# Conditioning attention: q and k split into bf16 parts in turned form and placed by DMA, LayerNorm halves added by GpSimd

## The diff under test

q, kept by token, is turned whole by four f32 transposes (`turn_q`); k of x is projected directly in its turned form (weights as the stationary side). The three bf16 parts are made on the turned 128 by 512 tiles: high by ScalarE, rest and middle by VectorE, low by GpSimd. The columns of Wq and Wk are reordered in the setup, so that one partition of a part holds (dimension, head pair) and a DMA of 128 KB can put a part at one of the six places in `cQT` or `cKT`: 12 such DMAs per sequence and one for the mask row, all from SyncE's queue, each group behind the part that it reads. `packs`, the 64 bf16 transposes per sequence and their copies out of PSUM are gone. SyncE's list has the placing, and its loop is unrolled. The f-side k goes into `qk_c`, and the own-key product is one GpSimd instruction instead of two. In the LayerNorm, GpSimd adds the two halves first (`xsum`, `hsum`), and mean and variance are one matmul each instead of two. All four engines have a new merged list (PE's is shown in part; VectorE's, ScalarE's and GpSimd's are replaced in the same way).

```diff
-CONDITION = ([("rows", 0)] + [("project", (t, c)) for t in range(TILES) for c in range(3)]
-             + [("own_key", t) for t in range(TILES)] + [("pack", t) for t in range(TILES)]
-             + [("pack_low", t) for t in range(TILES)] + [("turn_pack", (t, s, g)) for t in range(TILES) for s in range(2) for g in range(2)]
+CONDITION = ([("rows", 0), ("project", 0), ("part", 1), ("project", 1), ("project", 2), ("turn_q", 0), ("part", 0),
+              ("project", 3), ("project", 4), ("own_key", 0)]
              + head_steps() + [("mix", n) for n in range(3)])
...
 ORDER = dict(
...
+        def by_dim(ap):
+            return ap.rearrange("p (j b d) -> p b d j", j=CH // 2, b=2)
+        def in_order(ap):
+            return ap.rearrange("p (b d j) -> p b d j", j=CH // 2, b=2)
...
+        qk_c = front.take(TILES * 2 * D).rearrange("p (t c) -> p t c", t=TILES)
+        rest = front.take(2 * KD * N).rearrange("p (s c) -> p s c", s=2)
+        prod = front.take(TILES * D).rearrange("p (t c) -> p t c", t=TILES)
+        parts = front.take(2 * PARTS * KD * N // 2).bitcast(BF16).rearrange("p (s a c) -> p s a c", s=2, a=PARTS)
...
+            def place(to, placed, made, s, part, seq, terms):
+                sp.wait_ge(S[made], upto(seq, made, PER[made]))
+                for m in terms:
+                    sp.dma_start(to[m * CDH:(m + 1) * CDH, :, :], parts[:, s, part, :]).then_inc(S[placed], 16)
+            def place_parts(seq):
+                if seq > 0:
+                    sp.wait_ge(S["c_turned"], upto(seq, "c_turned", 0))
+                sp.dma_start(cKT[PACK - 1:PACK, :, :], key_mask[seq:seq + 1, :].rearrange("p (a t) -> p a t", a=1)
+                             .broadcast_to([1, CH, N])).then_inc(S["ck_placed"], 16)
+                place(cKT, "ck_placed", "key_high", 1, 0, seq, (0, 1, 5))
+                place(cKT, "ck_placed", "key_mid", 1, 1, seq, (2, 3))
+                place(cQT, "cq_placed", "query_high", 0, 0, seq, (0, 2, 4))
+                place(cKT, "ck_placed", "key_low", 1, 2, seq, (4,))
+                place(cQT, "cq_placed", "query_mid", 0, 1, seq, (1, 3))
+                place(cQT, "cq_placed", "query_low", 0, 2, seq, (5,))
...
+            sp.wait_ge(setup_done, 1)
+            for i in range(seqs + LAGS):
                 if i < seqs - 1:
-                    load_residual(i + 1)
+                    next_rows(i)
+                if i < seqs:
+                    place_parts(i)
+                    load_maxima(i)
+                if i >= LAGS:
+                    store(i - LAGS)
+                    if i < seqs + LAGS - 1:
+                        load_residual(i - LAGS + 1)
...
-                    nc.gpsimd.tensor_tensor(prod[:, n, :], qk_c[:, n, 0:D], kf_c[:, n, :],
+                    pool.wait_ge(S["biased"], upto(seq, "biased", 2))
+                    nc.gpsimd.tensor_tensor(prod[:, :, :], qk_c[:, :, 0:D], qk_c[:, :, D:2 * D],
                                             ALU.mult).then_inc(S["self_product"], 1)
                 if name == "split":
...
+                if name == "part":
+                    mid, low = (("query_mid", "query_low"), ("key_mid", "key_low"))[n]
+                    pool.wait_ge(S[mid], upto(seq, mid, 1))
+                    nc.gpsimd.tensor_tensor(parts[:, n, 2, :], rest[:, n, :], parts[:, n, 1, :],
+                                            ALU.subtract).then_inc(S[low], 1)
             def layer(seq, name, n):
-                if name != "rotate":
+                if name == "finish":
                     return
                 l, t = n[0:2]
-                pool.wait_ge(SL[l]["floored"], upto(seq, "floored", t + 1))
-                nc.gpsimd.tensor_tensor(inv[:, l, t, :], ssq_f[:, l, t, :],
-                                        minus_half[:, :], ALU.pow).then_inc(SL[l]["inv_norm"], 1)
+                if name == "rotate":
+                    pool.wait_ge(SL[l]["floored"], upto(seq, "floored", t + 1))
+                    nc.gpsimd.tensor_tensor(inv[:, l, t, :], ssq_f[:, l, t, :],
+                                            minus_half[:, :], ALU.pow).then_inc(SL[l]["inv_norm"], 1)
+                elif name == "mean":
+                    both = shifted(X_attn[l])
+                    pool.wait_ge(SL[l]["x_attn"], upto(seq, "x_attn", KD))
+                    was = previous(l, seq)
+                    if was:
+                        pool.wait_ge(SL[was[0]]["normed"], upto(was[1], "normed", 1))
+                    nc.gpsimd.tensor_tensor(xsum, both[:, 0, :], both[:, 1, :], ALU.add).then_inc(SL[l]["x_added"], 1)
+                elif name == "variance":
+                    pool.wait_ge(SL[l]["dev_squared"], upto(seq, "dev_squared", 1))
+                    nc.gpsimd.tensor_tensor(hsum, hsq[:, 0, :], hsq[:, 1, :], ALU.add).then_inc(SL[l]["dev_added"], 1)
...
+                elif name == "part" and n == 1:
+                    act.wait_ge(S["projected"], upto(seq, "projected", 1))
+                    for b in range(KD):
+                        nc.scalar.activation(parts[:, 1, 0, b * N:(b + 1) * N], ps[:, C0, b * N:(b + 1) * N], ACT.Identity,
+                                             bias=key_bias[:, b:b + 1]).then_inc(S["key_high"], 1)
+                elif name == "part":
+                    act.wait_ge(S["query_turned"], upto(seq, "query_turned", 1))
+                    nc.scalar.activation(parts[:, 0, 0, :], ps[:, C0 + 1, :], ACT.Copy).then_inc(S["query_high"], 1)
...
-                    t, c = n
-                    if t == 0:
+                    if n == 0:
                         pe.wait_ge(S["in_copied_dve"], upto(seq, "in_copied_dve", 1))
                         pe.wait_ge(S["in_copied_act"], upto(seq, "in_copied_act", 1))
...
+                        for b in range(KD):
+                            for k in range(KD):
+                                last = mm(ps[:, C0, b * N:(b + 1) * N], cw_s[:, k, D + b * P:D + (b + 1) * P],
+                                          in_T[:, 0, k, :], start=(k == 0), stop=(k == KD - 1))
+                    elif n < 3:
+                        t = n - 1
+                        if n == 2:
+                            pe.wait_ge(S["key_rest"], upto(seq, "key_rest", KD))
+                        for k in range(KD):
+                            last = mm(ps[:, C0 + n % 2, :], in_T[:, 1, k, t * P:(t + 1) * P],
+                                      cw_s[:, k, 0:2 * D], start=(k == 0), stop=(k == KD - 1))
+                    else:
+                        s = n - 3
+                        if s == 0:
+                            pe.wait_ge(S["biased"], upto(seq, "biased", 2))
+                        else:
+                            pe.wait_ge(S["query_rest"], upto(seq, "query_rest", 1))
+                        for t in range(TILES):
+                            for k in range(KD):
+                                last = mm(ps[:, C0 + s, t * D:(t + 1) * D], in_T[:, s, k, t * P:(t + 1) * P],
+                                          cw_s[:, k, 2 * D:3 * D], start=(k == 0), stop=(k == KD - 1))
                     last.then_inc(S["projected"], 1)
...
+                elif name == "turn_q":
+                    pe.wait_ge(S["biased"], upto(seq, "biased", 2))
+                    for b in range(KD):
+                        for t in range(TILES):
+                            last = nc.tensor.transpose(ps[:, C0 + 1, b * N + t * P:b * N + (t + 1) * P],
+                                                       qk_c[:, t, b * P:(b + 1) * P], ident)
+                    last.then_inc(S["query_turned"], 1)
                 elif name == "score":
                     u = n
                     if u == 0:
-                        pe.wait_ge(S["cq_ready"], upto(seq, "cq_ready", 2 * TILES))
-                        pe.wait_ge(S["ck_ready"], upto(seq, "ck_ready", 2 * TILES))
+                        pe.wait_ge(S["cq_placed"], upto(seq, "cq_placed", PER["cq_placed"]))
+                        pe.wait_ge(S["ck_placed"], upto(seq, "ck_placed", PER["ck_placed"]))
+                    if u < 2:
+                        pe.wait_ge(S["biased"], upto(seq, "biased", 3 + u))
...
-                    pe.wait_ge(SL[l]["x_attn"], upto(seq, "x_attn", KD))
                     was = previous(l, seq)
                     if was and was[0] == 0:
                         pe.wait_ge(SL[0]["x_ffn"], upto(was[1], "x_ffn", KD))
                     elif was:
                         pe.wait_ge(S["out_ready"], upto(was[1], "out_ready", 1))
-                    for k in range(KD):
-                        last = mm(ps[:, N0, 0:N], mean_w[:, :], shifted(X_attn[l])[:, k, :],
-                                  start=(k == 0), stop=(k == KD - 1))
-                    last.then_inc(SL[l]["mean"], 1)
+                    pe.wait_ge(SL[l]["x_added"], upto(seq, "x_added", 1))
+                    mm(ps[:, N0, 0:N], mean_w[:, :], xsum, start=True, stop=True).then_inc(SL[l]["mean"], 1)
                 elif name == "variance":
```

(153 more changed lines are left out.)

95 lines of the change are left out of this document (12 added, 83 removed).

## What the kernel has to compute

```python
query = seq2 + b_self                                   # seq2 = fside, seq1 = x
q = (query @ Wq + bq)                                   # 16 heads of 16
k = (concatenate([seq1 + b_prev, seq2 + b_self], 1) @ Wk + bk)
v = (concatenate([seq1, seq2], 1) @ Wv + bv)
score_prev = einsum('bhqd,bhkd->bhqk', q, k[:, :, :l1]) * SCALE      # masked by seq_len1
score_self = (q * k[:, :, l1:]).sum(-1, keepdims=True) * SCALE
weights = softmax(concatenate([score_prev, score_self], -1))
attn = einsum(weights[..., :-1], v[:, :, :l1]) + weights[..., -1:] * v[:, :, l1:]
cond = attn @ Wo + bo
# twice: x = x + local_attention(shift_token(x)) @ wo
h = shift_token(x)
mu = h.mean(-1, keepdims=True); var = h.var(-1, keepdims=True)
h = (h - mu) / jnp.sqrt(var + 1e-05) * lg + lb
# x = x + (a * gelu(g)) @ w2 + b2, with a, g = split(h @ w1 + b1)
```

## The kernel as it stood

| what | before |
|---|---|
| time, median of 3 runs (lowest to highest) | 3978.5 us (3974.77 to 3979.97) |
| the profiled execution's own time | 3978.39 us |
| its span | 3976.5 us |
| TensorE matmul busy | 3792.9 us, 95%, 22372 instructions |
| VectorE busy | 2785.0 us, 70% |
| ScalarE busy | 2342.7 us, 59% |
| GpSimd busy | 785.9 us, 20% |
| mean granted clock of TensorE | 0.978 of full speed |
| DMA: the hardware queue's share of 16 engines | 3.6%, 48096 packets |

### Its profile

How to read it: one execution, slowest core, us unless ns; L and a number is a source line. 1 busy time by engine, 2 the same in 40 slices (tenths; PEclk the granted TensorE clock), 3 DMA queues, 4 the chain that set the end, 5 groups by cost and what they waited for, 6 DMA issues and landing times.

```text
span 3976.5 us, 63340 instructions
## 1 busy us (share of the span) xinstructions
PE 3792.9 (95%) x22372; PEld 2553.4 (64%) x22372; DVE 2785.0 (70%) x7663; ACT 2342.7 (59%) x5248; POOL 785.9 (20%) x976
## 2 busy tenths in 40 slices
PE   6799999999999999999999999999999999999977
PEld 3556666666666666666666666666666666666655
DVE  3567777777777777777767777777777777777653
ACT  2356566656566655656665656665656665665643
POOL 1121222122222212122112122212122221212100
PEclk6799999999999999999999999999999999999998
DMA  3000000000000000000000000000000000000000
GB/s 120 6 6 6 12 12 12 12 7 7 12 12 12 12 12 6 6 12 12 12 12 7 6 12 12 12 12 7 7 12 12 12 12 12 4 9 7 7 6 8
DMA packets 48402, 48.89 MB, mean 12 GB/s; under 512 B 8716, under 2 KB 46816, under 8 KB 48096
## 3 DMA queue, kind: packets, MB, share of 16 engines
q1 hardware_dynamic: 48096, 44.87, 3.6%
HBM read 35.69 MB, written 8.39 MB: 11 GB/s over the span
## 4 chain that ended last, share of the span: by engine, by line
PE 74%; DVE 15%; ACT 4%; POOL 3%; issue 3%; DMA 0%; SPq 0%; POOLq 0%; DVEq 0%; ACTq 0%
PE ps L976 13%; PE ps L871 9%; PE ps L989 8%; PE ps L885 6%; PE ps L729 4%; PE ps L938 4%; PE ps L918 3%; PE ps L927 3%; PE ps L947 3%; POOL inv L544 3%; PE ps L758 3%; PE ps L786 3%; PE ps L905 2%; PE ps L776 2%; PE ps L811 2%
## 5 line engine op out<-in xcount | busy, mean ns | idle before, releaser
L976 PE MATMUL ps<-feed_area,w_s 128*128 128x256 f32 x2560 | 595.3, 384 | 7.4 <-DVE feed_area L1257 6.3
L544 POOL TENSOR_TENSOR inv<-ssq_f,minus_half 128x16 f32<-128x16 f32 x128 | 419.0, 3273 | 860.7 <-DVE ssq_f L1193 860.7
L642 ACT ACTIVATE attn_area<-attn_area,f_nb,inv 128x128 f32<-128x128 f32 (+1 forms) x1024 | 546.1, 538 | 20.7 <-DVE f_nb L1221 19.9
L976 PEld LDWEIGHTS ps<-feed_area,w_s 128*128 128x128 f32 x2560 | 479.1, 192 | 93.1 <-issue 16.8
L1130 DVE TENSOR_REDUCE c_mx<-ps 128x2 f32<-128x512 f32 x512 | 343.4, 687 | 144.6 <-PE ps L758 141.3
L1217 DVE CUSTOM_DVE_ANT_0 attn_area<-ps,cst 128x128 f32<-128x128 f32 (+1 forms) x1024 | 304.0, 353 | 150.0 <-issue 150.0
L1267 DVE SCALAR_TENSOR_TENSOR feed_area<-ps,b_s,feed_area 128x256 f32<-128x256 f32 (+1 forms) x384 | 184.6, 481 | 272.3 <-ACT feed_area L664 263.1
L595 ACT ACTIVATE cond_area<-ps 128x512 f32<-128x512 f32 x512 | 298.6, 596 | 123.1 <-PE ps L776 118.8
L989 PE MATMUL ps<-feed_area,w_s 128*128 128x256 f32 x1536 | 355.3, 381 | 0.7 <-DVE feed_area L1267 0.7
L633 ACT ACTIVATE attn_area<-ps 128x512 f32<-128x512 f32 x256 | 152.5, 596 | 321.5 <-PE ps L905 318.7
L664 ACT ACTIVATE feed_area<-ps,b_s 128x256 f32<-128x256 f32 x320 | 150.9, 472 | 313.6 <-PE ps L976 313.2
(11 more groups left out here) (150 smaller groups left out, 7062.7 us busy)
## 6 DMA issues: line engine op xcount, KB each, us to landing
x_rows<-in_x SPq DMA_DIRECT2D x32, 256.0 KB, 2.8
f_rows<-in_fside_BxSxS SPq DMA_DIRECT2D x32, 256.0 KB, 3.0
res_rows<-in_x SPq DMA_DIRECT2D x32, 256.0 KB, 2.8
out<-res_rows SPq DMA_DIRECT2D x32, 256.0 KB, 2.2
wqkv_s<-in_L_ffn_wqkv SPq DMA_DIRECT2D x2, 1536.0 KB
w_s<-in_L_ffn_w SPq DMA_DIRECT2D x2, 1364.0 KB
cond_area<-cond_area SPq DMA_DIRECT2D x128, 6.0 KB
w_s<-in_L_ffn_w SPq DMA_DIRECT2D x2, 640.0 KB
```

Of the source, the lines that this page charges most:

```text
L544: nc.gpsimd.tensor_tensor(inv[:, l, t, :], ssq_f[:, l, t, :], minus_half[:, :], ALU.pow).then_inc(SL[l]["inv_norm"], 1)
L642: nc.scalar.activation(soft[:, h % SOFT, lo:hi], soft[:, h % SOFT, lo:hi], ACT.Exp, bias=f_nb[:, l, q, h:h + 1], scale=inv[:, l, q, h:h + ...
L976: last = mm(ps[:, N0 + f % 2, c * N:(c + 1) * N], w1_s[:, l, k, lo:lo + P], hn[:, k, :], start=(k == 0), stop=(k == KD - 1))
```

## On the chip

The kernel now needs 5.3% less time.

The changed kernel took 3765.47 us (median; 3761.19 to 3767.51) against 3976.64 us (3972.49 to 3979.97) for the kernel before in the same runs: the ratio is 0.9468, with a 95% interval of 0.9452 to 0.9484. That is 211 us, or 5.3%, less.

A forecast was written before the change was run, and what follows sets the result against it. TensorE, busy 117.58 of 120 us, was taken to bound the kernel: 3978.5 - 114 (pack transposes) - 56 (LayerNorm) + 14 (q transposes) = 3822 us; with about 10 us for waits, setup and drain, 3832 us, range 3790 to 3895.

The forecast's parts named there:

- The pack transposes, 114 us: 64 bf16 transposes per sequence leave TensorE; sixteen take 0.89 us start to start, so 3.56 us per sequence, 114 us over 32.
- The LayerNorm halves, 56 us: Half of each mean and variance matmul pair leaves TensorE in two layers: 1.76 us per sequence, 56 us in all.
- The four transposes of q that were added, 14 us: `turn_q` adds four f32 transposes per sequence to TensorE: 0.45 us each group, 14 us in all.
- The projections keep their work: TensorE's projections still process the same 5,120 columns per sequence, in more and narrower matmuls, so no time is added or removed.
- Only 2.4 us of 120 are idle now, so better ordering can give back little: In the middle of the run TensorE idles only 2.4 us of 120, so new stream lists can gain little.
- 10 us for new waits: Allowance of about 10 us for new waits and a slightly longer setup and drain, added to 3822 us.
- the sum: TensorE's work removed and added, from the old time: 3978.5 - 114 - 56 + 14 = 3822 us.
- The placements' latency: 13 placements per sequence precede the first score; only the last three add latency, which other streams' matmuls were to cover.
- The strongest way to end slower: Each sequence waits for its queued placement copies: 8 us exposed per sequence would be 256 us, time about 4078 us.

## Afterwards

### Why the prediction was wrong in size and right in direction

The forecast was 3832 us with a range of 3790 to 3895; measured were 3765 us. The direction and the main cause held; what the old conditioning chain and the old order cost beside TensorE's work was missing.

The main cause is TensorE's work. It was busy 98% of the middle of the run at the full granted clock, and with the 64 transposes and the four LayerNorm matmul pairs per sequence put back on it the changed kernel took 3929.3 us and not 3765.5: 164 of the 211 us hang on these instructions. An iteration takes 111.0 us and not 118.1, and the end of the run, from the last sequence's first instructions on TensorE, is 20 us shorter.

- **The pack transposes, 114 us.** Right. Put back as 64 transposes per sequence that nobody reads, they cost 112 us (3877.6 us). Reading their price from the start of one group to the start of the next was good; the busy time of the group in the profile, 152.4 us, counts the overlap with its neighbours and would have been 40 us too high.
- **The LayerNorm halves, 56 us.** Somewhat too large. The matmuls put back cost 48 us (3813.2 us). With GpSimd's additions taken away as well the kernel took 3806.0 us; the ranges of the two overlap and an iteration is 112.6 us long in both, so no cost of the additions is shown. The gain of this part is 40 to 48 us.
- **The four transposes of q that were added, 14 us.** TensorE's own row in the changed kernel, 128 transposes busy for 19.4 us with overlap, does not contradict it. It was not measured alone.
- **The projections keep their work.** Their three groups are busy for 303.5 us after (64.3 + 115.3 + 123.9) and 304.6 us before. Right.
- **"Only 2.4 us of 120 are idle now, so better ordering can give back little", and 10 us for new waits.** This step failed: beside TensorE's work the sum had 10 us more, and the runs show some 70 us less (49 and 23). Idle time of 2% over 3977 us is some 80 us, half of the 156 us that the sum took off, and it was not asked which chain held it. Two things stood in its place:
  - The conditioning change alone, with the LayerNorm of before and the old order of the streams (but for the places of the new first steps), took 3829.1 us against 3975.8 us, 147 us less. TensorE's net work is 98 us of that: the 112 us measured less the estimated 14. The other 49 us are not that work, and most of them are marked as waits: in the stretch from 500 to 3400 us TensorE's idle time fell from 60.5 to 28.4 us, or 1.3 us per iteration and some 42 us over 32 sequences. The largest, 1.2 us per iteration and 46.0 us in all, was TensorE waiting to turn probabilities that VectorE had not normalized yet. VectorE stood in the block of casts for the packs; two of these took 0.91 us instead of 0.41 while GpSimd subtracted beside them, and a 32-column negation behind them took 0.66 us. In this stretch that wait was 29.8 us before and is gone after: nearly all of the 32 us by which the marked idle time fell. It came by VectorE's queue and not by TensorE's rows of the transposes.
  - The new order of the streams gave 23 us more (3829.1 to 3806.0 us). By one trace of each, an iteration went from 113.1 to 112.6 us, some 14 us over the run, and the end of the run from 361.5 to 342.1 us, while the start became 9.6 us longer. TensorE's marked idle time from 500 to 3400 us hardly fell (28.4 to 25.7 us), so what makes the iteration shorter is not located. With GpSimd's additions present the new order is worth 42 us (3807.9 against 3765.5 us); TensorE's marked wait for them accounts for 6 us of the 19 us more.
- **The placements' latency.** The strongest way to end slower, that each sequence waits for its DMAs, did not happen: TensorE waited for placements twice, 25.2 us in all, in the first two sequences, although one lands only 4.2 us after its issue and not after 2.8, as the 256 KB load does. In the middle of the run no such wait stands. (Of the last three placements, which the prediction put behind the low part of q, one reads that part and two read the middle part.) The start of the run, up to the turn of the fourth sequence's rows, grew by 6.8 us (303.2 us before, 310.0 us after). How much of it is the placements' is not shown: with the LayerNorm matmuls put back and the same placements it is 303.8 us, and from 80 to 100 us the granted clock was 0.80 there and 0.52 in the changed kernel.

From the old kernel to the new one it is then 147 us for the conditioning, 23 for the order and 40 for the LayerNorm. Each step starts from the kernel where the one ahead of it ended, so that they add up to 210 us is no check. A check is the kernel with the 64 transposes and the LayerNorm matmuls put back: it keeps 49 us of the gain, or some 63 us if the added transposes of q are reckoned at 14, and the two parts above beside TensorE's work are 72 us.

What stays open: that the stretched casts caused the 1.2 us wait is read from the timeline; no run took away GpSimd's subtractions and left the casts. How the 49 us divide between the stretch, the copies out of PSUM, the places of the new first steps in the old order and smaller stalls isn't shown.

### What to carry to other kernels

In a kernel where one engine is busy 98% of the time, price what leaves it from start to start in the timeline, and then also list its remaining idle time by the instruction that ended it: here a 1.2 us wait that returned in every iteration was as large as the whole LayerNorm part. Work taken from an engine that is busy only 70% of the time can still be on the path, if it stands in a block in its queue ahead of the one instruction for which the busy engine waits. The 12 copies by DMA per sequence made TensorE wait only in the first two sequences; after that, other streams' work lay between their issue and their first use.

### What the runs showed of the hardware that was not expected

In the kernel before, VectorE's casts of one shape (128 by 512) took 0.41 us or 0.91 us. The long ones lie wholly beside GpSimd's subtractions. Of the two short ones of an iteration, the second had GpSimd beside it only from 0.16 us after its start, and the first only as it began. Over the 64 casts of one line the shortest took 409 ns, the median 898. The negation of 32 columns took 656 to 662 ns in the kernel before and 181 to 183 ns in the changed kernel, where, in the iteration that starts at 1975.94 us, GpSimd is idle beside it. The Trainium skill (SBUF — State Buffer, "Who interferes with whom") says that casts and `tensor_scalar` can run in modes in which VectorE and GpSimd lock a shared pair of ports for a whole instruction. The trace agrees, as these instructions are stretched only where GpSimd reads and writes SBUF beside them from start to end; a subtraction that starts after the cast does not stretch it. No run took GpSimd's instructions away and left the casts.

Placing 12 copies of 128 KB per sequence raised the DMA engines' share in the middle from 0.03 to 0.13, and TensorE's instructions are no longer for it: the largest group, a matmul of the feed-forward, takes 382 ns on average, and 384 before. The same section of the Trainium skill says that DMAs do not contend with the engines' ports; these rows agree for TensorE.
